# Attention row maxima in pairs: both row halves of TensorE interleaved, VectorE's other work between the pairs

**Profile.** The page is one execution under the profiler, slowest core; times in us unless marked ns, Lnnn a source line. Parts: engine busy times, 40 slices in busy tenths (PEclk is TensorE's granted clock), DMA queues, the critical chain, the costliest instruction groups (busy, mean ns, idle before and its releaser), DMA issues. The chain is left out here.

```text
span 527.9 us, 12939 instructions
## 1 busy us (share of the span) xinstructions
PE 404.5 (77%) x4099; PEld 297.8 (56%) x4099; DVE 329.0 (62%) x1107; ACT 281.1 (53%) x672; POOL 299.0 (57%) x468
## 2 busy tenths in 40 slices
PE   3579999898989889999898863057777677879760
PEld 2445666565666556665665542046777667776660
DVE  6365788677877778897868653425455555553392
ACT  2114667665776557666654742046566566652055
POOL 4602443765686467665845876305556565556183
PEclk9755999998999789998987985559888897889895
DMA  2612377642332223232200104522222222220653
GB/s 81 156 44 60 81 208 193 144 92 69 84 89 77 67 67 103 72 83 65 74 13 22 38 21 137 129 56 76 70 75 71 71 81 71 79 71 11 197 183 101
DMA packets 74144, 45.95 MB, mean 87 GB/s; under 512 B 12849, under 2 KB 69955, under 8 KB 74076
## 3 DMA queue, kind: packets, MB, share of 16 engines
q1 hardware_dynamic: 66008, 34.29, 24.5%
q0 software_dynamic: 4544, 8.44, 4.9%
q10 hardware_dynamic: 3524, 2.39, 1.7%
HBM read 18.61 MB, written 14.28 MB: 62 GB/s over the span
## 5 line engine op out<-in xcount | busy, mean ns | idle before, releaser
L902 DVE TENSOR_REDUCE row_max<-M 128x2 f32<-128x512 f32 (+1 forms) x192 | 126.5, 676 | 35.3 <-PE M L1198 28.2
L707 ACT ACTIVATE probs<-S 128x768 f32<-128x768 f32 x128 | 103.1, 812 | 57.2 <-PE S L1167 33.6
L672 POOL DMA_INDIRECT results<-y_rows x78 | 78.7, 1009 | 66.0 <-DVE y_rows L1112 46.6
L1194 PE MATMUL M<-k_stack,q_stack 64*128 64x128 bf16 (+1 forms) x512 | 71.8, 268 | 15.7 <-DVE row_max L902 13.8
L662 POOL DMA_INDIRECT sorted_rows<-x,row_no x64 | 63.7, 996 | 23.6 <-issue 13.6
L620 POOL TENSOR_SCALAR_AFFINE_SELECT probs<-probs 128x256 f32<-128x256 f32 x128 | 50.3, 418 | 37.6 <-ACT probs L707 36.6
L800 ACT ACTIVATE hT<-S,probs 128x128 f32<-128x128 f32 x156 | 52.1, 380 | 25.1 <-PE S L1378 15.0
L1378 PE MATMUL S<-rows_t,probs 128*128 128x128 f32 x312 | 56.9, 313 | 10.4 <-ACT hT L800 7.7
L1385 PE MATMUL M<-probs,hT 128*128 128x128 f32 x312 | 54.9, 304 | 11.2 <-DVE y_rows L1112 10.1
L1103 DVE COPY probs<-experts 128x642 f32 x78 | 46.4, 596 | 23.9 <-DVE y_rows L1112 12.8
L1217 PE MATMUL O<-probs,diag 128*32 128x256 f32 (+1 forms) x1024 | 59.8, 356 | 1.2 <-DVE row_chosen L948 1.2
(11 more groups left out here) (190 smaller groups left out, 717.7 us busy)
## 6 DMA issues: line engine op xcount, KB each, us to landing
q_stack<-diag SPq DMA_DIRECT2D x96, 64.0 KB
rows<-sorted_rows SPq DMA_DIRECT2D x78, 64.5 KB
k_stack<-diag SPq DMA_DIRECT2D x78, 64.0 KB
xin<-in_L_attn_target_dram SPq DMA_DIRECT2D x16, 128.0 KB, 2.5
xres<-in_L_attn_target_dram SPq DMA_DIRECT2D x16, 128.0 KB
q_stack<-results SPq DMA_DIRECT2D x8, 256.0 KB, 3.1
k_stack<-results SPq DMA_DIRECT2D x8, 256.0 KB, 3.7
out_dram<-probs SPq DMA_DIRECT2D x8, 256.0 KB, 2.4
```

The lines of the kernel that those rows point to most:

```text
L672: pool.indirect_dma_start(results, bass.IndirectOffsetOnAxis(ap=y_rows[:, slot, D:ROW].bitcast(U32), axis=0), y_rows[:, slot, 0:D], None, ...
L707: act.activation(probs[:, n].rearrange("p (a q) -> p a q", a=2), S[n % 2][:, :].rearrange("p (a q) -> p a q", a=2)[:, :, 0:T + P], ACT.Exp ...
L902: dve.tensor_reduce(row_max[:, (r - 2) % R, a, g0:g0 + ng, half], M[a][:, :].rearrange("p (h k) -> p h k", h=ng), X, ALU.max).then_inc(m_r ...
L1194: pe.matmul(bank[:, j * keys:j * keys + keys], q_stack[rows, b, g0 + j, half * P:half * P + P], k_stack[rows, b, g0 + j, 0:keys], start=(j ...
```

**Timings so far.**

- three runs: 527.44, 529.60, 535.29 us, median 529.6
- profiled execution: 529.67 us, its span 527.9 us
- busy share of the span: TensorE 77%, VectorE 62%, ScalarE 53%, GpSimd 57%
- 60 to 300 us (attention, steady), 240 us: TensorE busy 216.40, VectorE 187.92, ScalarE 154.56, GpSimd 155.15 us
- granted TensorE clock there, by stretches of 20 us: between 0.83 and 1.00

**Task.**

```python
# x: (16, 256, 128); per sequence, 16 heads of size 8
qkv = x @ w_qkv
scores = einsum('bhqd,bhkd->bhqk', q, k) / sqrt(8)      # causal
attn = softmax(scores, axis=-1)
x = x + layernorm(x + (attn @ v) @ w_proj + b_proj)
x = layernorm(x)                                        # first block ends
logits = x @ gate_w.T                                   # 14 experts, top 2
out = sum over the top 2: w * (gelu(x @ w1[e] + b1[e]) @ w2[e] + b2[e])
x = layernorm(x + clip(x + out, -100, 100))
```

**Modification.** The list of units stays the same, and so do the matmuls and the reductions. TensorE now makes units `2u` and `2u + 1` together in slots 0 to 5 (before: one in slot 0, two in slots 1 to 5, one in slot 6). Within a pair the matmuls alternate between the two row halves and banks, and the pair waits until both units of the previous pair are reduced. VectorE reduces the two units of a pair one after the other, and its other work, in part in another order, stands between the pairs. The rank matmuls and the transposes of the new sequence now stand before the pair of slot 1.

```diff
@@ -379,9 +379,10 @@
                     M_UNITS.append((0, a, 2 * p - 2, 4))
         NM = len(M_UNITS)
-        def m_units(u):
-            return range(max(0, 2 * u - 1), min(NM, 2 * u + 1))
+        def m_pair(u):
+            return (2 * u, 2 * u + 1) if 2 * u < NM else ()
         def s_unit(t, u):
@@ -921,7 +922,6 @@
                 q = (t - 6) % 2
-                reduce(0)
                 if on(t - 6):
                     dve.wait_ge(index_done, TT * (t - 5))
                     dve.tensor_tensor(chosen[:, :, :, :], top_i[:, :, 0:2, None].broadcast_to([P, TT, 2, E]),
@@ -932,17 +932,12 @@
                     dve.wait_ge(y_ready, t - 4)
                     for i in range(TT):
                         dve.bn_stats(stats[:, i], y[:, i]).then_inc(stats_done, 1)
+                reduce(0)
+                reduce(1)
+                if on(t - 5):
                     wait_apart(dve, stats_done, (2 * TT) * (t - 5) + TT)
                     for i in range(TT):
                         dve.bn_aggr(moments[:, i], stats[:, i]).then_inc(stats_done, 1)
-                    dve.wait_ge(stats_done, 2 * TT * (t - 4))
-                    for i in range(TT):
-                        dve.scalar_tensor_tensor(out=yg[:, i], in0=y[:, i], scalar=moments[:, i, 0:1], in1=gamma_all[:, :],
-                                                 op0=ALU.subtract, op1=ALU.mult).then_inc(yg_done, 1)
-                reduce(1)
-                reduce(2)
                 if on(t - 6):
                     dve.wait_ge(rank_ready, t - 5)
                     dve.tensor_tensor(row_chosen[:, :, :, :], chosen[:, :, :, :],
@@ -951,6 +946,27 @@
                     dve.wait_ge(both_done, t - 5)
                     with nc.allow_low_precision("counts are small"):
                         dve.tensor_reduce(seen[1 - q], both[:, q].rearrange("p k e -> p e k"), X, ALU.add).then_inc(seen_done, 1)
+                reduce(2)
+                reduce(3)
+                if on(t - 5):
+                    dve.wait_ge(stats_done, 2 * TT * (t - 4))
+                    for i in range(TT):
+                        dve.scalar_tensor_tensor(out=yg[:, i], in0=y[:, i], scalar=moments[:, i, 0:1], in1=gamma_all[:, :],
+                                                 op0=ALU.subtract, op1=ALU.mult).then_inc(yg_done, 1)
+                if on(t - 6):
+                    dve.wait_ge(rank_read, t - 5)
+                    n = (r - 6) % R
+                    with nc.allow_low_precision("whole numbers"):
+                        dve.tensor_reduce(row_no[:, n * 2 * TT:(n + 1) * 2 * TT],
+                                          row_chosen[:, :, :, :].rearrange("p i k e -> p (i k) e"), X, ALU.add).then_inc(row_ready, 1)
+                reduce(4)
+                reduce(5)
+                if t == B + 4:
+                    dve.wait_ge(counts_ready, 1)
+                    dve.tensor_tensor(pad_row[:, :], G[:, 0:E], region_at[:, :], ALU.add).then_inc(pad_rows_done, 1)
+                if on(t) and not early(t):
+                    split(t, r)
                 if on(t - 5):
                     dve.wait_ge(rstd_done, t - 4)
                     dve.wait_ge(yg_done, TT * (t - 4))
@@ -959,46 +975,29 @@
                         last = dve.scalar_tensor_tensor(out=ys[:, i], in0=yg[:, i], scalar=rstd[:, i:i + 1], in1=x_beta[:, i],
                                                         op0=ALU.mult, op1=ALU.add)
                     last.then_inc(ys_done, 1)
-                reduce(3)
-                if on(t - 6):
-                    dve.wait_ge(rank_read, t - 5)
-                    n = (r - 6) % R
-                    with nc.allow_low_precision("whole numbers"):
-                        dve.tensor_reduce(row_no[:, n * 2 * TT:(n + 1) * 2 * TT],
-                                          row_chosen[:, :, :, :].rearrange("p i k e -> p (i k) e"), X, ALU.add).then_inc(row_ready, 1)
-                reduce(4)
-                if t == B + 4:
-                    dve.wait_ge(counts_ready, 1)
-                    dve.tensor_tensor(pad_row[:, :], G[:, 0:E], region_at[:, :], ALU.add).then_inc(pad_rows_done, 1)
-                if on(t) and not early(t):
-                    split(t, r)
-                reduce(5)
                 reduce(6)
+                reduce(7)
                 if on(t - 5):
                     dve.wait_ge(ys_done, t - 4)
                     for i in range(TT):
                         dve.bn_stats(stats2[:, i], ys[:, i]).then_inc(stats2_done, 1)
-                reduce(7)
                 if on(t - 5):
                     after(dve, centred2, t - 5)
                     wait_apart(dve, stats2_done, (2 * TT) * (t - 5) + TT)
                     for i in range(TT):
                         dve.bn_aggr(moments2[:, i], stats2[:, i]).then_inc(stats2_done, 1)
-                if on(t - 4):
-                    invert_sums(0)
                 reduce(8)
+                reduce(9)
                 if t == 2:
                     keep_values(t, r)
                 if on(t - 4):
+                    invert_sums(0)
+                if on(t - 4):
                     normalise_heads(0)
-                reduce(9)
+                reduce(10)
+                reduce(11)
                 if on(t - 4):
                     invert_sums(1)
-                reduce(10)
                 if on(t - 4):
                     normalise_heads(1)
                 if on(t - 5):
@@ -1006,8 +1005,6 @@
                     after(dve, scattered[(r - 5) % R], 16 * 2 * TT * ((t - 5) // R))
                     dve.tensor_copy(x2[:, (r - 5) % R, :, :, D].bitcast(U32),
                                     place[:, t - 5].rearrange("p i k -> p k i")).then_inc(placed, 1)
-                reduce(11)
                 if on(t - 2):
                     dve.wait_ge(m_reduced, NM * (t - 1))
@@ -1168,11 +1165,11 @@
                                              stop=True, skip_group_check=True)
                 last.then_inc(s_ready, 1)
-            def maxima(t, r, i):
-                half, a, g0, ng = M_UNITS[i]
+            def maxima(t, r, pair):
+                half, _, g0, ng = M_UNITS[pair[0]]
                 keys = P * (half + 1)
                 b = (r - 2) % R
-                if i == 0:
+                if pair[0] == 0:
                     if t == 2:
                         pe.wait_ge(folded, 4)
                         pe.wait_ge(consts_v, 2)
@@ -1183,21 +1180,24 @@
                     if on(t - 6):
                         pe.wait_ge(index_done, TT * (t - 5))
-                if i == 1 and on(t - 3):
-                    pe.wait_ge(shift_copied, t - 2)
-                after(pe, m_reduced, NM * (t - 2) + i - 1)
-                rows = slice(TILE * a, TILE * a + TILE)
-                bank = M[a]
+                    if on(t - 3):
+                        pe.wait_ge(shift_copied, t - 2)
+                after(pe, m_reduced, NM * (t - 2) + pair[0])
                 for j in range(ng):
-                    pe.matmul(bank[:, j * keys:j * keys + keys], q_stack[rows, b, g0 + j, half * P:half * P + P],
-                              k_stack[rows, b, g0 + j, 0:keys], start=(j == 0), stop=False, skip_group_check=True)
+                    for a in range(2):
+                        rows = slice(TILE * a, TILE * a + TILE)
+                        pe.matmul(M[a][:, j * keys:j * keys + keys], q_stack[rows, b, g0 + j, half * P:half * P + P],
+                                  k_stack[rows, b, g0 + j, 0:keys], start=(j == 0), stop=False, skip_group_check=True)
                 for c in range(2):
-                    diag = bank[:, :].rearrange("p (h k) -> p h k", h=ng)[:, :, keys - P + TILE * c:keys - P + TILE * c + TILE]
-                    last = pe.matmul(diag, mask_m[rows, c], ident_fold[rows, None, :].broadcast_to([TILE, ng, TILE]), start=False,
-                                     stop=(c == 1), skip_group_check=True)
-                last.then_inc(m_ready, 1)
+                    for a in range(2):
+                        rows = slice(TILE * a, TILE * a + TILE)
+                        diag = M[a][:, :].rearrange("p (h k) -> p h k", h=ng)[:, :, keys - P + TILE * c:keys - P + TILE * c + TILE]
+                        last = pe.matmul(diag, mask_m[rows, c], ident_fold[rows, None, :].broadcast_to([TILE, ng, TILE]), start=False,
+                                         stop=(c == 1), skip_group_check=True)
+                        if c == 1:
+                            last.then_inc(m_ready, 1)
             def values(t, r, s, k):
                 pe.wait_ge(masked, NP // 2 * s + k + 1)
@@ -1267,10 +1267,6 @@
                             pe.transpose(M[0][:, 0:E], gate_raw[:, :], ident[0:E, 0:E]).then_inc(gate_turned, 1)
                     if u == 2 and on(t) and not early(t):
                         project(t, r)
-                    for i in m_units(u) if on(t - 2) else ():
-                        if i == 2 and on(t) and not early(t):
-                            turn_x(t, r, lap)
```

(5 more changed lines are left out.)

**Forecast.** Neither TensorE nor VectorE alone bounds the kernel; they hand two banks back and forth. At most 1.7 us idle won, less 0.4 left and 0.4 to 0.6 at the end: about 0.7 us times 15, 10 us, so 519.5 us, range 506 to 532.

**Effect.** The kernel now needs 2.1% more time.

The changed kernel took 543.63 us (median of 10 runs, 538.06 to 549.13), the kernel before 533.37 us (median of 10 runs, 527.44 to 541.03): a ratio of 1.0213, 95% interval 1.016 to 1.0267. The ratio and its interval, here and in the experiments, compare only executions in the faster of the two states that each kernel can fall into, while the medians are of all. The change made the kernel slower, by 1.6 to 2.7%, and the time is above the forecast range. The profiled execution took 536.01 us with a span of 534.3 us, which is at the low end of the kernel's runs, so its trace shows less of the loss than the medians do (6.4 us of span, 10.3 us of median).

The account below looks back on a forecast made before the run.

Parts of the forecast that it names:

- the prediction's sum: Attention iteration: idle time won before the maxima, less idle left and end-of-iteration cost, net about 0.7 us, times 15: 10 us.
- up to 1.7 us of VectorE's idle time: VectorE's wait before the row maxima, at most 1.7 us an iteration, claimed as what the path can win.
- less 0.4 us: VectorE's idle time left before the maxima: a pair's refill, about 0.6 us, hidden in three of five gaps, nearly in others.
- 0.80 us falling to 0.40 for a pair: TensorE's maxima matmuls: alternating the halves cuts a pair from 0.80 to about 0.40 us, 2.4 us an iteration.
- the 38 us of TensorE time: TensorE's saving on the maxima over the whole kernel: six pairs, 2.4 us an iteration, 38 us in all.
- most of TensorE's saving would be off the path: Attention iteration: most of TensorE's 38 us wins no time, because VectorE's own work fills about 13 of 16.8 us.
- the wait for a new pair is nearly hidden: Refill of a pair, about 0.6 us, hidden behind VectorE's work in three of five gaps and nearly in the others.
- 0.4 to 0.6 us for the head scaling: End of iteration: last head scaling and copy of places now stand between last reduction and shift, costing 0.4 to 0.6 us.
- VectorE's own work stayed: Attention iteration: VectorE's own work fills about 13 us of the 16.8 and stays.
- The way to the other side: Banks filled and emptied together: VectorE idles about 0.5 us more in six slots, about 541 us; slower by over 2%: 0.12.

**Why the prediction was wrong.**

**The main cause.** The pair's joint wait made the kernel slower, and it is the step that the prediction's sum put at nothing. The sum credited an iteration with up to 1.7 us of VectorE's idle time less 0.4 us, and charged nothing for TensorE, which in the changed kernel may start a pair only when both units of the last one are reduced. With the changed slots and the changed order of VectorE's work, but each unit waiting for its own bank and the matmuls not alternated, the kernel took 533.9 us, 0.998 of the kernel before; with the wait for both reductions put back and nothing else, 547.1 us, 1.024 (the slowest run of the first took 540.5 us, the fastest of the second 544.6 us). By the two ratios the wait costs 2.6%, and the alternating of the matmuls, for which the wait was accepted, gives back at most some tenths of a per cent: 1.021 and 1.016 in two measurements of the changed kernel. TensorE stood idle for reductions 31.0 us out of 260 in the changed kernel, 18.1 us with each unit waiting for its own bank and 9.4 us in the kernel before. How the wait turns into time is less clear than that it does: the rise from 9.4 to 18.1 us cost nothing that could be measured.

**The gain on TensorE was misread.** The prediction took 0.40 us from the start of one unit to the start of the next (216.41 to 216.81 us) as the price of a unit made in turn, and 0.80 us falling to 0.40 for a pair. That distance held a wait: the second unit of that stretch started only when VectorE had left its bank, after two reductions that ended at 216.75 us. Elsewhere in the kernel before, where both banks were free, the six score matmuls of two units start before the first of their masks (the first two rows; the third is of the two reductions):

```profile
212.99 0.41 PE L1194 MATMUL M<-k_stack,q_stack 64*128 64x256 bf16 x6
213.22 0.40 PE L1198 MATMUL M<-ident_fold,mask_m 64*128 64x128 bf16 x4
...
215.48 1.27 DVE L902 TENSOR_REDUCE row_max<-M 128x4 f32<-128x512 f32 x2
```

With the alternation taken out of the changed kernel, a pair made half after half starts its four score matmuls at 186.70 us and its four masks at 186.93 us, 0.23 us later; alternated by hand it is 187.46 and 187.69 us, 0.23 us again. So the 38 us of TensorE time were not to be had by alternation. The prediction said rightly that most of TensorE's saving would be off the path; it did not see that the kernel before had the overlap already whenever both units were ready. The Trainium skill, "TensorE: Matmul & The Clock Gate", section "The mechanism" of its part on packing small matmuls, has matmuls of different row groups run at once, which this trace bears out, and it says that matmuls start strictly in program order; here the trace differs, since score matmuls of the odd half start ahead of mask matmuls of the even half that stand before them in the program, and the measurement decides.

**VectorE's idle time was taken as the thing to win, and it did not shrink.** The prediction counted on up to 1.7 us an iteration before the maxima and left 0.4 us of it. Of the 15.9 us behind this figure only 9.2 us, 1.0 us an iteration, were waits for the mask matmuls. In the same 160 us the idle time went from 15.9 to 17.6 us, and its part for the mask matmuls from 9.2 to 11.7 us. In calm slots the wait for a new pair is nearly hidden, as forecast: VectorE idles for nothing before the pair of 188.09 us and for 0.22 us before that of 190.05 us.

**Some iterations are long, and this isn't explained by the wait alone.** Of 13 iterations, those over 17.8 us were 6 in the kernel before, 2 with only the joint wait put into it, 4 with the changed layout and each unit waiting for its own bank, 6 and 8 in two traces of the changed kernel, and 11 in the changed kernel without alternation. They are single executions, and the second count speaks against a plain rule that the joint wait makes iterations long. In all six traces the long ones go with a lower granted clock of TensorE: 0.86 to 0.91 on the average of a trace's long iterations, 0.95 to 0.99 on that of its others. Which of the two brings the other isn't shown. The calm iterations, from the third on, are no longer in the changed kernel's first trace (16.8 to 17.3 us) than with each unit waiting for its own bank (16.6 to 17.7 us). What makes an iteration long stays open.

**The end of the iteration is not set by the shift.** The prediction charged 0.4 to 0.6 us for the head scaling that now stands ahead of the shift, taking the shift for what the end of the iteration waits for. With the changed layout and each unit waiting for its own bank the shift came 1.0 us earlier than before (13.86 against 14.88 us after the output), and the wait from there to the gate grew by 1.4 us (2.60 against 1.23 us). Behind its last pair, TensorE has 4.4 us of other matmuls in order before the projection, and these set the end. The changed slots brought nothing by themselves: a ratio of 0.998.

**What was right.** VectorE's own work stayed, as forecast: the busy time of the reductions hardly moved (126.5 us before, 123.1 after). The Trainium skill, "TensorEngine Tiling (Array Packing)", section "PSUM Bottleneck", warns that packing speeds TensorE and not the emptying of PSUM; the trace agrees, with TensorE's busy time down by 23.7 us while a reduction took 683 ns instead of 676. The way to the other side was named, the two banks filled and emptied together, with 541 us; 543.6 was measured. It had a chance of only 0.12, and that the two times lie close is luck. Its terms don't give its time: 0.5 us in each of six slots is 3 us an iteration and 45 us in 15, so about 575 us. And in the slots it is TensorE that stands idle for VectorE, rather than VectorE for TensorE: VectorE's idle time before the maxima rose by only 1.7 us in 160, and its other loss falls at the end of the iteration.

**Ruled out.** The changed slots, VectorE's changed order, the rank matmuls and transposes moved ahead of the pair, and the wait for the shift's copy moved to the first unit: all of them are in the kernel of 533.9 us, ratio 0.998. VectorE's old order as a cure: with it and the pairs the kernel took 603.0 us, 1.132. The missing maxima in slot 6: with the last pair made there it took 576.0 us, 1.076.

**The clock.** The granted clock from 60 to 330 us was 0.91 in the profiled executions before and after, though 0.93 with each unit waiting for its own bank and 0.90 with the wait put back, so a part of the distance between these two may have gone through the clock. Over whole executions the means are nearly the same, 0.871 in the ten runs of the one and 0.869 in the four of the other, while the medians lie 13.2 us apart; the clock can hardly be all of it. How large its part is, the runs can't say.

**What stays open.** The joint wait alone, put into the kernel before, cost 0.95% (interval 0.25 to 1.66%) and not 2.6%. The changed layout makes it dearer, or one of the intervals is at its edge.

**What to carry to other kernels.**

Two buffers that are filled and emptied in turn are a lookahead of one. A change that hands them over together gives that up (here 2.6% of the time), and this must be paid for by a gain that is on the path. Before counting the time between two starts as the cost of the work, look whether the second start was released by another engine just then. When an engine gets done earlier, follow what the iteration waits for afterwards: here the other engine's matmuls in order. Idle time of an engine is not yet lost time: here it doubled once at no cost.

**What the runs showed of the hardware that was not expected.**

Matmuls on the two row halves run side by side without being alternated in the program: with two and two in turn they start as groups of four, 0.23 us from scores to masks as when they are alternated.

At some places, in the traces of before and after alike, ScalarE and VectorE stand still for 1.6 to 2.2 us behind matmuls whose records end long before, with no releaser in the profile, and then start within 0.12 us of each other. The changed kernel from 119 to 124 us: the stretch and its length in us, then the busy share, with the number of instructions, of TensorE's matmuls, its weight loads, VectorE, ScalarE and GpSimd, then TensorE's granted clock, the busy share of the DMA engines and GB/s:

```profile
119.00:120.00 1.00, 1.00 (x25) 0.79 (x22) 0.96 (x5) 0.52 (x2) 0.96 (x1) 1.00 0.04 8
120.00:121.00 1.00, 0.30 (x4) 0.06 (x1) 0.11 (x1) 0.76 (x1) 0.69 (x2) 1.00 0.32 87
121.00:122.00 1.00, 0.00 (x0) 0.00 (x0) 0.00 (x0) 0.00 (x0) 0.98 (x3) 1.00 0.97 308
122.00:123.00 1.00, 0.00 (x0) 0.00 (x0) 0.78 (x2) 0.66 (x1) 0.07 (x1) 0.58 0.03 8
123.00:124.00 1.00, 0.44 (x6) 0.32 (x8) 0.87 (x5) 0.42 (x2) 0.23 (x1) 0.50 0.03 8
```

TensorE stands idle too, and its granted clock falls from 1.00 to 0.50, the 1.2 GHz level, until 129 us. The kernel before has such a stop at 118.6 us, with 0.50 after it. In both the DMA engines are busy beside it (0.97 of the time and 308 GB/s here, 0.75 and 196 GB/s from 120 to 121 us before), but in a like stop of the changed kernel at 213 us they are busy for only 0.24 of the time. The cause isn't shown by any run here.
